# Moving the unit slots of a three-engine selective-scan pipeline, with the end of a chunk's work carried into the chunk after next

### What does this kernel compute?

```python
x = x + 0.5 * moe(layernorm(x))
y = layernorm(x)
# selective-scan block on y
h = rmsnorm(y, norm1_w)
z = (h @ in_proj_w.T) * sigmoid(h @ gate_proj_w.T)
dt = softplus(z @ dt_w.T + dt_b)
B, C = split(z @ x_proj_w.T)                      # 16 states each
dA  = exp(dt[..., None] * A)
dBz = (dt * z)[..., None] * B[:, :, None, :]
state = scan(state * dA + dBz)                    # over the tokens
ssm = einsum('bldn,bln->bld', state, C) + z * Dp
r = y + ssm @ out_proj_w.T
hn = rmsnorm(r, ffn_norm_w)
ff = (silu(hn @ ffn_gate_w.T) * (hn @ ffn_up_w.T)) @ ffn_down_w.T
x = x + r + ff
x = x + 0.5 * moe(layernorm(x))
```

### What does the change do?

`AT` gets new slots for nearly all steps. Its last steps now stand in slots 64 to 69: the back of a chunk runs on into the first `END` = 6 slots of the chunk after the next, by a new call in the slots of ScalarE and TensorE (`has_end`), and after the last chunk the end of the back of the chunk before it comes first. The four products of the skip term, which stood in two slots ahead of the first turn of the sums, now stand together behind that turn's wait. The four products for B, which stood in two slots, stand in one. The wait of the front's turn on the copies of the chunk before asks for all four copies instead of two. The store of a chunk is issued at state 2 instead of state 1.

```diff
 AT = {
-    "statistics": 0, "variance": 1, "pow": 2, "shift": 3, "ratio": 4, "layernorm": 5, "front_turn": 10, "hT": 13,
-    "gate": (16, 20, 24, 28), "in": (18, 22, 26, 30),
-    "gate_exp": (19, 23, 27, 31), "gate_ln": (19, 23, 27, 31), "gate_sigmoid": (20, 24, 28, 32),
-    "z": (21, 25, 29, 33), "residual": 25, "B": (33, 34), "B_copy": 37, "C": 39, "C_copy": 41,
-    "dt": (36, 38, 41, 43, 45, 47, 49, 51), "dt_exp": (41, 46, 50, 54), "dt_log": (42, 47, 51, 55),
-    "dt_ln": (44, 49, 53, 57), "dt_low": (44, 49, 53, 57), "dt_sum": (45, 50, 54, 58), "dtz": (46, 51, 55, 59),
-    "skip": (1, 2), "sum_turn": (4, 5, 6, 7), "ssm": (9, 10, 11, 11), "out": (12, 13, 14, 15),
-    "back_squares": (16, 18), "xa": (16, 18), "base": (17, 19), "back_mean": 19, "back_rms": 20, "back_row": 21, "back_turn": 22,
-    "hnT": 24, "ffn_gate_product": (25, 29, 35, 40, 44, 48), "ffn_up_product": (27, 31, 37, 42, 46, 50),
-    "ffn_exp": (27, 31, 37, 42, 46, 50), "ffn_ln": (27, 31, 37, 42, 46, 50),
-    "ffn_sigmoid": (28, 32, 38, 43, 47, 51), "ffn_gate": (29, 33, 39, 44, 48, 52),
-    "ffn_product": (30, 34, 40, 45, 49, 53), "down": (54, 55, 56, 57, 58, 59, 60, 61), "x2": (60, 63),
+    "statistics": 0, "variance": 1, "pow": 2, "shift": 3, "layernorm": 5, "ratio": 4, "front_turn": 14, "hT": 14, "gate": (16, 20, 24, 29), "in": (18, 22, 26, 31),
+    "gate_exp": (18, 22, 26, 31), "gate_ln": (19, 23, 27, 32), "gate_sigmoid": (20, 24, 28, 33),
+    "z": (21, 25, 29, 32), "residual": 22, "C": 37, "C_copy": 39, "B": 33, "B_copy": 35,
+    "dt": (35, 37, 40, 42, 45, 48, 50, 53), "dt_exp": (39, 44, 50, 55), "dt_log": (40, 46, 51, 56),
+    "dt_ln": (42, 47, 53, 58), "dt_low": (42, 47, 53, 58), "dt_sum": (43, 48, 54, 60), "dtz": (44, 49, 55, 60),
+    "sum_turn": (5, 6, 7, 8), "ssm": (10, 11, 12, 13), "out": (15, 16, 17, 18), "xa": (18, 20),
+    "back_squares": (18, 20), "base": (19, 21), "back_mean": 21, "back_rms": 21, "back_row": 24, "back_turn": 25,
+    "hnT": 27, "ffn_gate_product": (29, 34, 39, 44, 49, 54), "ffn_up_product": (29, 36, 41, 46, 51, 56),
+    "ffn_exp": (31, 36, 41, 46, 51, 56), "ffn_ln": (32, 37, 42, 47, 52, 57),
+    "ffn_sigmoid": (32, 37, 42, 47, 52, 57), "ffn_gate": (33, 38, 43, 48, 53, 58),
+    "ffn_product": (34, 39, 44, 49, 54, 59), "down": (60, 61, 62, 63, 64, 65, 66, 67), "x2": (65, 69),
 }
+END = max(AT["x2"]) + 1 - UNITS
...
-                    if n == 1:
+                    if n == 2:
                         if store:
                             store_rows(c - 2)
...
 # ScalarE and TensorE, in each slot
                     if has_front:
                         front(u, c + 1, 1 - q)
+                    if has_end and u < END:
+                        back(UNITS + u, c - 2, q)
                     if has_back:
                         back(u, c - 1, 1 - q)
...
 # ScalarE, after the last chunk
-            for u in range(UNITS):
+            for u in range(END):
+                back(UNITS + u, CHUNKS - 2, 0)
+            for u in range(UNITS + END):
                 back(u, CHUNKS - 1, 1, alone=True)
...
 # TensorE, front
-                        pe.wait_ge(s_ssm, EB * (c - 2) + 2)
+                        pe.wait_ge(s_ssm, EB * (c - 1))
...
 # TensorE, back
-                if u == AT["skip"][0]:
-
-                    fronts = min(c + 2, CHUNKS) if isinstance(c, int) else c + 2
-                    pe.wait_ge(s_C, fronts)
-                    pe.wait_ge(s_ea0, fronts * EB)
-                    pe.wait_ge(s_relu, fronts * EB)
-                    pe.wait_ge(s_skip, EB)
-                    for b in (2, 3):
-                        t_.matmul(pY[b][:, :], skip[:, b, :], z[:, q, b, :], start=True, stop=False)
-                if u == AT["skip"][1]:
-
-                    wait(pe, s_x2, 2 * c)
-                    for b in (0, 1):
-                        t_.matmul(pY[b][:, :], skip[:, b, :], z[:, q, b, :], start=True, stop=False)
                 for t in range(CT):
                     if u == AT["sum_turn"][t]:
 
                         pe.wait_ge(s_acc, WEIGHED * (c + 1) - CT + t + 1)
+                        if t == 0:
+
+                            wait(pe, s_x2, 2 * c)
+                            fronts = min(c + 2, CHUNKS) if isinstance(c, int) else c + 2
+                            pe.wait_ge(s_C, fronts)
+                            pe.wait_ge(s_ea0, fronts * EB)
+                            pe.wait_ge(s_relu, fronts * EB)
+                            pe.wait_ge(s_skip, EB)
+                            for b in range(EB):
+                                t_.matmul(pY[b][:, :], skip[:, b, :], z[:, q, b, :], start=True, stop=False)
...
 # TensorE, after the last chunk
-            for u in range(TURN_LAG):
-                states(UNITS - TURN_LAG + u, CHUNKS - 1)
-            for u in range(UNITS):
+            for u in range(END):
+                if u < TURN_LAG:
+                    states(UNITS - TURN_LAG + u, CHUNKS - 1)
+                back(UNITS + u, CHUNKS - 2, 0)
+            for u in range(UNITS + END):
                 back(u, CHUNKS - 1, 1, alone=True)
```

More of the change, by code:

```diff
@@ L903, in chunks @@
         def chunks(eng, slots):
-            slots(0, 0, True, False)
-            slots(1, 1, True, True)
+            slots(0, 0, True, False, False)
+            slots(1, 1, True, True, False)
             with eng.Fori(1, CHUNKS // 2 - 1) as j:
[L909 to L912, removed]
+                slots(j * 2, 0, True, True, True)
+                slots(j * 2 + 1, 1, True, True, True)
+            slots(CHUNKS - 2, 0, True, True, True)
+            slots(CHUNKS - 1, 1, False, True, True)
         def of(c, q, u):
@@ L1027, in input_of_scan, with slots @@
                 g.tensor_tensor(dB[:, u % B_BUFS, :], dtz[:, q, k, :], Bn[:, n % 2, :], ALU.mult).then_inc(s_dB, 1)
-            def slots(c, q, has_front, has_back):
+            def slots(c, q, has_front, has_back, has_end):
                 for u in range(UNITS):
@@ L1252, in front @@
                                 last.then_inc(s_fullF[DT_BANK[b]], 1)
[L1253 to L1260, removed]
+                if u == AT["B"]:
+                    pe.wait_ge(s_z, EB * (c + 1))
+                    for d in range(EB):
+                        last = t_.matmul(pF[0][0:2 * N, :], w["bc_w"][:, d, :], z[:, q, d, :], start=(d == 0), stop=(d == EB - 1))
+                    last.then_inc(s_fullF[0], 1)
                 if u == AT["C"]:
```

### Where does the old version spend its time?

How to read it: one execution, slowest core, us unless ns; L and a number is a source line. 1 busy time by engine, 2 the same in 40 slices (tenths; PEclk the granted TensorE clock), 3 DMA queues, 4 the chain that set the end, 5 groups by cost and what they waited for, 6 DMA issues and landing times. The chain is left out here.

```text
span 2499.5 us, 31915 instructions
## 1 busy us (share of the span) xinstructions
PE 2221.2 (89%) x8668; PEld 1345.7 (54%) x8669; DVE 1427.2 (57%) x2086; ACT 952.5 (38%) x1747; POOL 1308.6 (52%) x1094
## 2 busy tenths in 40 slices
PE   6999999999657798989889888977769999999998
PEld 3555666666333545555555546464534555666665
DVE  5212222222189999999999999999435122222222
ACT  3111221222355665657576666655223111212221
POOL 1631444444157868686778777786203703444443
PEclk9999999999869799999899999998889999999999
DMA  5323222222211101111110101111033322222222
GB/s 197 105 104 105 44 44 46 43 45 44 61 43 35 51 31 50 41 47 44 44 43 31 60 31 51 31 51 30 22 125 109 127 82 47 44 46 43 46 44 34
DMA packets 94343, 144.77 MB, mean 58 GB/s; under 512 B 13808, under 2 KB 69808, under 8 KB 91792
## 3 DMA queue, kind: packets, MB, share of 16 engines
q1 hardware_dynamic: 62800, 105.87, 12.8%
q0 software_dynamic: 31424, 37.53, 9.2%
HBM read 102.70 MB, written 40.65 MB: 57 GB/s over the span
## 5 line engine op out<-in xcount | busy, mean ns | idle before, releaser
L1027 POOL TENSOR_TENSOR b_dB<-b_dtz,b_Bn 128x512 f32<-128x512 f32 x512 | 654.7, 1283 | 295.3 <-DVE b_h L1425 246.3
L1425 DVE TENSOR_TENSOR_SCAN b_h<-b_dA,b_state,b_dB 128x512 f32<-128x512 f32 x512 | 647.4, 1269 | 10.6 <-ACT b_dA L1168 3.4
L1211 PE MATMUL b_pH<-const,b_h 128*128 128x128 f32 x2048 | 334.8, 291 | 186.3 <-DVE b_acc L1435 152.9
L1168 ACT ACTIVATE b_dA<-b_dt,b_negA 128x512 f32<-128x512 f32 x512 | 352.1, 688 | 337.3 <-DVE b_h L1425 331.8
L1211 PEld LDWEIGHTS b_pH<-const,b_h 128*128 128x128 f32 x2048 | 248.9, 148 | 374.0 <-issue 153.1
L1435 DVE SCALAR_TENSOR_TENSOR b_acc<-b_pH,b_C,b_acc 128x512 f32<-128x512 f32 x480 | 348.9, 727 | 16.1 <-PE b_pH L1211 13.2
L320 POOL DMA_INDIRECT x<-a_ys,a_slot_ids x71 | 112.5, 1584 | 153.5 <-DVE a_ys L692 142.0
L320 POOL DMA_INDIRECT out<-c_ys,c_slot_ids x71 | 112.3, 1582 | 153.6 <-DVE c_ys L692 142.0
L661 DVE TENSOR_TENSOR c_hs<-c_sg,c_pU 128x512 f32<-128x512 f32 x71 | 48.8, 687 | 237.9 <-PE c_pU L455 237.9
L661 DVE TENSOR_TENSOR a_hs<-a_sg,a_pU 128x512 f32<-128x512 f32 x71 | 48.8, 687 | 236.8 <-PE a_pU L455 236.8
L312 POOL DMA_INDIRECT c_xs<-normed_c,c_slot_ids x71 | 69.3, 977 | 155.3 <-PE c_pX L446 154.1
(11 more groups left out here) (302 smaller groups left out, 3552.3 us busy)
## 6 DMA issues: line engine op xcount, KB each, us to landing
b_Bn<-b_rows SPq DMA_DIRECT2D x128, 256.0 KB, 3.3
Wa<-moe SPq DMA_DIRECT2D x9, 1536.0 KB, 7.6
Wc<-moe SPq DMA_DIRECT2D x9, 1536.0 KB, 7.4
a_x_all<-x SPq DMA_DIRECT2D x8, 512.0 KB, 8.5
normed_a<-a_xnb SPq DMA_DIRECT2D x8, 512.0 KB, 2.9
x<-a_ys SPq DMA_DIRECT2D x16, 256.0 KB, 2.1
b_xf<-x SPq DMA_DIRECT2D x8, 512.0 KB, 4.8
b_xb<-x SPq DMA_DIRECT2D x8, 512.0 KB, 3.9
```

The lines of the kernel that those rows point to most:

```text
L1027: g.tensor_tensor(dB[:, u % B_BUFS, :], dtz[:, q, k, :], Bn[:, n % 2, :], ALU.mult).then_inc(s_dB, 1)
L1168: a.activation(dA[u % A_BANKS][:, :], dt[:, q, k, :], ACT.Exp, scale=negA[:, k * N + n:k * N + n + 1]).then_inc(s_dA, 1)
L1211: last = t_.transpose(bank[:, i * P:(i + 1) * P], part, ident)
L1425: v_.tensor_tensor_scan(h[:, n % H_BUFS, k, :], dA[u % A_BANKS][:, :], dB[:, u % B_BUFS, :], initial=state[:, n, k:k + 1], op0=ALU.mult, o ...
```

### How fast was the old version?

| what | value |
|---|---|
| time, median of 3 runs | 2501.29 us (2500.96 to 2502.69) |
| profiled execution | 2501.29 us |
| span of the profiled execution | 2499.5 us |
| first and last start of a scan | 708.0 and 1772.4 us |
| busy over the span: TensorE, VectorE, ScalarE, GpSimd | 2221.2, 1427.2, 952.5, 1308.6 us |
| busy in the 120 us from 1240 us: TensorE, VectorE, ScalarE, GpSimd | 103.73, 117.67, 81.46, 87.37 us |

### What was expected?

The prediction took VectorE to set the pace in the selective-scan stage, so that the change only removes or adds waits. Its terms, -10 + 9 + 8 + 3 = +10 us, gave 2511 us; it predicted 2510 us, between 2486 and 2528.

### What happened to the run time?

Slower: a run takes 3.4% more time than it did.

The changed kernel took 2588.66 us (median of 6 runs, 2584.15 to 2591.67) against 2501.89 us for the kernel before beside it: a ratio of 1.0344, 95% interval 1.0332 to 1.0358, 87 us slower. The profiled execution took 2583.8 us, with a span of 2582.0 us.

What follows compares the result with a forecast made beforehand.

Steps and rivals of the forecast that it cites:

- That VectorE sets the pace and the change can only take away or add waits: Selective-scan stage: VectorE's scans and sums stand almost end to end, with 10.6 and 16.1 us of idle before them.
- A saving of about 10 us, from down products spread over the next chunk and a more even spacing: Down-product slots of 2.16 us, four of eight moved to the next chunk's first slots: 1.3 us saved a chunk.
- A decay late by 1.3 us behind the front's turn and its copy, both in slot 14, 9 us in all: Slot 14: turn (1.06 us) and copies (1.29 us) make ScalarE's next decay late in seven chunks, adding 9 us.
- The fourth z asked for a slot ahead of its sigmoid, 1.3 us in six chunks, 8 us: Slots 32 and 33: z is asked for before its sigmoid, which stands behind three more activations, adding 8 us.
- At the end, 3 us net, four slots of down products between the last states less two saved in the loop: Kernel's end: half of chunk 6's down products run between the last states, adding 3 us net.
- The direction: Whole kernel: slower at chance 0.50, against 0.34 for faster and 0.16 for within 0.2%.

Runs made afterwards that it cites:

- the loosened kernel: Changed kernel with front's turn in slot 12, output products in 13 to 16, two early skip products, gate, input, up and B products spread: 2555.10 us, 1.0219.
- five edits of it: Changed kernel with front's turn earlier (2584.57 us), early skip products (2585.16), filled thin slots (2588.02), or that turn plus output products in slots 14-17 (2567.85) or 13-16 (2571.45).

### Why was the prediction right in direction and wrong in size and mechanism?

The main cause of the 87 us, as far as the runs show it: the new slots put TensorE's products into bursts, and a burst is longer than the two slots by which a state's turn runs ahead of its sum. In slots 16 to 18 of a chunk TensorE takes 11.3 us where VectorE needs 5.5; in slot 29 three products stand in one slot; in slot 5 four skip products (from 1142.5 to 1146.0 us in one chunk, 3.5 us) stand ahead of the turn of the sums. VectorE then waits for the turned state, or for a decay that ScalarE can't make while it stands in its queue for a product. VectorE's waits in the scan stage rose from 22.5 to 106 us. Moving the products of these bursts apart brought back 34 us (2555.1 us), putting all the back's steps into their old slots 48 us (2540.5 us, so the front's new slots alone cost 40 us), and 28 us more of TensorE work in the slots with little of it cost nothing (2588.0 us): it is the order of the work and not its amount. The remaining 53 us of the loosened kernel are read from its waits (72 us in the stage) and shown by no run. Part of the cost is the clock's: between bursts TensorE has so little to do that its granted clock fell to 0.50 in places (from 1157 to 1160 us in one chunk, behind 1.09 us of work in 3).

- **That VectorE sets the pace and the change can only take away or add waits** held: scans stayed at 1271 ns (1269 before) and sums at 728 (727), and the scan stage grew by 77.1 us, with its waits.
- **A saving of about 10 us, from down products spread over the next chunk and a more even spacing**: only the first part was there. From slot 54 on, a chunk before had 0.2 to 0.9 us of waits for turned states, some 4 us in all; after, these are gone except around the start of the last chunk (1.9 us), so this part gave 2 to 3 us. The spacing as a whole became less even, and that is the step that failed: the prediction called it more even without adding up TensorE's work by slot. The trace of before held the numbers: turn to turn 2.6 us with one output product, 2.15 us with one gate product, in slots of 1.83 us.
- **A decay late by 1.3 us behind the front's turn and its copy, both in slot 14, 9 us in all**: the wait is there, 2.44 to 2.56 us in seven chunks, 17.6 us, twice the term. The turn took 1.91 us, not 1.06, at a granted clock of 0.50, which can be 0.85 us of the 1.2 us missing in each; no run shows that part alone. But it couldn't be added up: with the turn two slots earlier the wait went and the time stayed (2584.6 us). The waits for turned states rose by 17.3 us instead, about half of it in the burst of slots 15 to 18 and half in slot 32, where the gate product of slot 29 now ran at the lower clock in five of six chunks (3.1 to 3.6 us instead of 1.88).
- **The fourth z asked for a slot ahead of its sigmoid, 1.3 us in six chunks, 8 us**: 1.34 to 1.47 us in six chunks and 0.76 in one, 9.1 us. The size was right, by luck in this run: what ended the wait was the fourth input product, late behind the three products of slot 29. The sigmoid's wait stands under it: with these products moved apart, the same 1.34 us ended with the sigmoid.
- **At the end, 3 us net, four slots of down products between the last states less two saved in the loop**: behind the last scan's start the kernel took 6.2 us more, against some 7 for four slots of 1.83 us; what the loop saved is the 2 to 3 us above. The last seven sums of the changed kernel wait for their states, as in this row:

```profile
1860.05 0.75 DVE L1436 SCALAR_TENSOR_TENSOR b_acc<-b_pH,b_C,b_acc 128x512 f32<-128x512 f32 x1 [1.33 <-PE b_pH L1215]
```

- **What it left out** is the larger part: the skip products behind the turn's wait (22.9 us of waits in slot 9), the output products that now share slots 16 and 18 with gate and input products (26.5 us in slots 18 to 21), the state behind slot 29 (8.4 us) and the products for B (10.8 us with the turn of C). The range, 2486 to 2528 us, allowed for no burst at all. The direction came out as leaned to, with a chance of 0.50, but mostly for reasons that the forecast did not have.

What stays open: the new back's slots with the old front's, the later store and the carried end by themselves, and how much the clock adds to the waits in slots 16 and 36, behind the front's turn and the products for B. With all these products moved apart the kernel still took 53 us more than before; its trace shows where VectorE waits (0.24, 0.66, 2.37 and 1.34 us in one chunk, more further on), but no kernel without those waits was run.

### What carries over to other kernels?

When a change moves steps in a pipeline of in-order engines, add up each engine's work slot by slot from the trace, and compare the running sum with the pace of the engine that sets it and with the lag that the buffers allow; looking only at which steps share a slot finds a part of the waits. A wait that is read off a trace isn't a saving: here one of 17.6 us was taken away and as much came in its place, in the burst right behind it and where the clock of the same engine now fell. Spreading the burst by a slot as well gave 17 us. So move the burst and not its first victim, and look at the granted clock again after each edit.

### What did the runs show of the hardware?

TensorE's granted clock fell to 0.50 of full speed, the 1.2 GHz level of its two, behind a stretch in which it had only the turns of states (1.77 us busy of 3 at 1151, 1.09 of 3 at 1154), and an eight-transpose turn took 1.91 us instead of 1.06. The Trainium skill's page "TensorE: Matmul & The Clock Gate", Part 1, tells of these two levels, and of idle stretches that bring the lower one; the trace agrees on the level, with 0.50 from 1157 to 1160 us, behind a stretch in which TensorE was not idle but thinly used. The page's section "Why this matters for your kernels" advises keeping TensorE busy; here repeated turns kept the clock at 1.00 through the same stretch and the kernel took 2588.0 us, no less, since the engine that sets the pace waited for the burst behind it. Elsewhere the clock did reach the pace: a gate product at the lower level took 3.04 to 3.58 us instead of 1.88, and VectorE's wait behind it was 2.55 to 2.68 us instead of 0.95 to 0.98, in 18 of 36 chunks of the changed kernel and five edits of it.
